# VectorE adds the gathered sums to the node rows in the third network's node pass

### Which function is being tuned?

```python
h = jnp.maximum(_layernorm(x, axis=-1), 0.0)
x = x + _L1_gnn_ref(h, ...)                 # second network: its sums per node are added to x
h = jnp.maximum(_layernorm(x, axis=-1), 0.0)            # h_init below
# third network, _L2_gnn_ref, aggr1 and aggr2 being the sums over a node's edges:
    h1 = jax.nn.relu(aggr1 + bias1 + h @ loop_w1)
    h2 = jax.nn.relu(aggr2 + bias2 + h1 @ loop_w2)
    v = h2 + h
    r = (v - mu) * jax.lax.rsqrt(var + LN_EPS) * ln_g + ln_b
x = x + r
h = jnp.maximum(_layernorm(x, axis=-1), 0.0)            # input of the fourth network
```

### Which lines change?

The function `join`, which computes X2 = X1 + G part 0, is taken from GpSimd's walk and put into VectorE's walk, directly ahead of `stats1`, with the same waits, operands and semaphore. GpSimd keeps the gathers and `add_bias`.

```diff
@@ block.gpsimd
-                def join(s, r):
-                    pool.wait_ge(xread[s % 2], arrived(s, 2))
-                    pool.wait_ge(got[s % RG], arrived(s, RG, KT))
-                    if s >= RX:
-                        pool.wait_ge(added, s - RX + 1)
-                    nc.gpsimd.tensor_tensor(X2[:, s % RX, :, :], X1[:, s % 2, :, :], G[:, s % RG, :, 0, :], ALU.add).then_inc(joined, 1)
-
-                walk(n, [(0, gather), (1, join), (4, add_bias)])
+                walk(n, [(0, gather), (4, add_bias)])
@@ block.vector
+                def join(s, r):
+                    dve.wait_ge(xread[s % 2], arrived(s, 2))
+                    dve.wait_ge(got[s % RG], arrived(s, RG, KT))
+                    if s >= RX:
+                        dve.wait_ge(added, s - RX + 1)
+                    nc.vector.tensor_tensor(X2[:, s % RX, :, :], X1[:, s % 2, :, :], G[:, s % RG, :, 0, :], ALU.add).then_inc(joined, 1)
+
                 walk(n, [(2, lambda s, r: n1.finish(nc, dve, s, s % 2)), (7, lambda s, r: n3.finish(nc, dve, s, s % 2)), (6, deviation),
-                         (1, stats1), (5, mix), (6, add)])
+                         (1, join), (1, stats1), (5, mix), (6, add)])
```

### Where does the old version spend its time?

One profiled execution on the slowest core, in us unless ns is written; L12 is line 12 of the kernel. 1 busy time (PEld: TensorE's weight loads), 2 busy tenths in 40 slices (PEclk: granted clock), 3 DMA queues, 4 the chain that ended last, 5 costly groups with the idle time before them and its releaser, 6 DMA issues. The chain is left out here.

```text
span 5206.0 us, 67323 instructions
## 1 busy us (share of the span) xinstructions
PE 3736.9 (72%) x16746; PEld 2877.5 (55%) x16746; DVE 3013.3 (58%) x8851; ACT 1528.7 (29%) x3721; POOL 2218.4 (43%) x2058
## 2 busy tenths in 40 slices
PE   4664788887865639999699995778422445579994
PEld 1333566656754428888588884555211234458873
DVE  7985766667752337666466664999622322235553
ACT  0220543336753412122011112444211000025553
POOL 0881445547742145443133325666366257730000
PEclk5885799997876769999899997888655778889995
DMA  4001344446631132221111115666344545520009
GB/s 168 2 2 3 102 125 131 131 127 182 183 107 39 61 105 65 64 63 51 46 32 36 36 30 176 223 224 228 114 137 135 176 132 143 141 64 0 0 12 285
DMA packets 400866, 530.90 MB, mean 102 GB/s; under 512 B 64425, under 2 KB 340468, under 8 KB 400570
## 3 DMA queue, kind: packets, MB, share of 16 engines
q1 hardware_dynamic: 317627, 303.73, 18.2%
q0 software_dynamic: 83072, 225.26, 16.1%
HBM read 322.78 MB, written 206.03 MB: 102 GB/s over the span
## 5 line engine op out<-in xcount | busy, mean ns | idle before, releaser
L1697 DVE SCALAR_TENSOR_TENSOR l2e_M<-psum,coef,l2e_M 128x256 f32<-128x256 f32 x1332 | 580.7, 479 | 291.5 <-PE psum L1601 264.1
L1601 PE MATMUL psum<-l2e_Bhigh,l2e_gThigh 128*128 128x512 f32 x1480 | 584.7, 395 | 21.2 <-DVE l2e_M L1697 21.2
L1601 PE MATMUL psum<-l2e_Blow,l2e_gThigh 128*128 128x512 f32 x1480 | 581.1, 393 | 0.0
L1601 PE MATMUL psum<-l2e_Bhigh,l2e_gTlow 128*128 128x512 f32 x1480 | 580.1, 392 | 0.0
L1562 POOL TENSOR_TENSOR l2e_Mlow<-l2e_M,l2e_Mhigh 128x512 fp32r<-128x512 f32 x74 | 95.4, 1289 | 661.3 <-ACT l2e_Mhigh L1650 661.3
L2151 PE MATMUL psum<-ne_H 128*128 128x257 f32 x592 | 202.0, 515 | 206.9 <-DVE ne_H L2134 203.1
L1025 PE MATMUL psum<-l_W,l_aggT 128*128 128x256 f32 x1184 | 325.5, 398 | 0.0
L1601 PEld LDWEIGHTS psum<-l2e_Bhigh,l2e_gThigh 128*128 128x128 f32 x1480 | 280.8, 190 | 80.7 <-DVE l2e_M L1697 24.1
L1601 PEld LDWEIGHTS psum<-l2e_Bhigh,l2e_gTlow 128*128 128x128 f32 x1480 | 280.4, 189 | 59.6
L1601 PEld LDWEIGHTS psum<-l2e_Blow,l2e_gThigh 128*128 128x128 f32 x1480 | 280.6, 190 | 56.1
L1633 ACT ACTIVATE l2e_gThigh<-psum 128x512 fp32r<-128x512 f32 x74 | 44.3, 599 | 897.5 <-PE psum L1577 897.5
(11 more groups left out here) (417 smaller groups left out, 9658.4 us busy)
## 6 DMA issues: line engine op xcount, KB each, us to landing
sums<-R SPq DMA_DIRECT2D x148, 256.0 KB
node_sums<-zero SPq DMA_DIRECT2D x1, 18944.0 KB
na_X<-in_x SPq DMA_DIRECT2D x37, 512.0 KB, 4.8
x<-na_X SPq DMA_DIRECT2D x37, 512.0 KB, 3.7
node_sums<-l2e_res SPq DMA_DIRECT2D x74, 256.0 KB, 2.1
nd_X<-x SPq DMA_DIRECT2D x37, 512.0 KB, 5.4
x<-nd_X SPq DMA_DIRECT2D x37, 512.0 KB, 5.2
h<-nd_H SPq DMA_DIRECT2D x37, 512.0 KB, 6.0
```

The lines of the kernel that those rows point to most:

```text
L1601: ins = nc.tensor.matmul(C.bank[1 + (i + 2 * par) % 4][:, :], gT[x][:, par, 2 * j + h, :], B[y][:, h, 2 * p:2 * p + 2, :].rearrange("p b d ...
L1697: ins = nc.vector.scalar_tensor_tensor(out=out, in0=bank, scalar=c, in1=out, op0=ALU.mult, op1=ALU.add)
```

### How long did it take before?

| what | value |
|---|---|
| median of 3 runs | 5204.19 us (5199.8 to 5207.51) |
| the profiled execution's own time | 5208.84 us |
| its span in the profile | 5206.0 us |
| busy share of the span: TensorE, VectorE, ScalarE, GpSimd | 72%, 58%, 29%, 43% |
| the node pass of the third network in the span | about 3165 to 3710 us |
| granted TensorE clock, mean of the execution | 0.821 |

### Did it help?

The kernel now needs 0.89% more time.

The kernel got slower: 5250.56 us (5247.22 to 5254.02) against 5205.03 us for the kernel before in the same series. The ratio is 1.0089, with a 95% interval of 1.0071 to 1.0106.

The account below looks back on a forecast made before the run. VectorE was taken to bound the pass. Per step, 1.19 us for the join less 0.15 and 2.1 at line 507 gave about -1.0 us, some -33 us over 37 steps: 5171 us, range 5150 to 5203 us.

Parts of the forecast that it names:

- VectorE bounds the pass, so its time counts in full: In the pass, VectorE is busy 97.77 of 100 us, so every microsecond added or removed there counts in full.
- The join adds 1.19 us: On VectorE, the added tensor_tensor of 1024 elements costs +1.19 us a step, taken alone +44 us.
- While GpSimd adds two tensors, a two-input VectorE instruction stands, and single-input statistics don't: At line 507, waits on GpSimd's additions explain 0.59 and 2.19 us; without the join 0.15 and 2.1 us are saved.
- can start when the last gather ends, 3412.67, and the last line 1895 instruction, 3413.03: GpSimd's bias addition then runs to about 3415.4 beneath the statistics of X3; the second line 507 saves 2.1 us.
- The strongest way to the other side: Bias addition precedes the fourth line 1895 instruction, which stands 2.35 us: +0.7 to +0.85 us a step, about 5233 us.
- The 13% given to a slower kernel: For the whole kernel, the chance of being slower by over 0.2%, given as 0.13.

### Why was the prediction wrong?

The prediction was 5171 us, faster by 0.6%. The kernel took 5250.56 us, slower by 0.9%. The main cause is where GpSimd's bias addition now falls. It starts the moment the last gather of a step has ended on GpSimd, while VectorE is in the middle of its four scaled additions into X3 (line 1895), and VectorE stands for it for 2.70 us a step. With the changed kernel's bias addition left out, the time is 5163.26 us: where it stands, it costs 87.3 us. In the kernel before it cost 66.9 us (5204.45 against 5137.57 us without it). The difference of 20.4 us, with the join's own net price of 25.7 us, is the whole loss of 46.1 us.

Point by point:

- *VectorE bounds the pass, so its time counts in full.* Right. It was busy for 97.8% of the stretch before and 97.0% after. With the bias addition left out, the step fell to 13.1 us in the changed kernel and to 12.1 in the kernel before, so TensorE, with about 11.5 us a step, held neither.
- *The join adds 1.19 us.* Right: 1.19 us, 1.22 from start to start. The join on GpSimd had made the first line 507 (four elements of the norm's bias) stand for 0.25 us, so the net price is about 1.0 us a step: 25.7 us over the pass, ramps included, by two kernels that both leave the bias addition out (5163.26 and 5137.57 us). The Trainium skill, page "GPSIMD Engine Reference", section "Key points", calls VectorE about twice as fast for elementwise work; the trace agrees, with 1.19 us against 2.35 us for this addition.
- *While GpSimd adds two tensors, a two-input VectorE instruction stands, and single-input statistics don't.* Right, and both line 507 instructions fell to 0.16 us once no GpSimd addition lay beside them. In the kernel before, statistics took the same 1.41 us beneath an addition as elsewhere. The Trainium skill, page "SBUF — State Buffer", section "SBUF: two separate sides", says that VectorE and GpSimd share a pair of ports as an exclusive lock, which a VectorE instruction with two SBUF inputs needs. The timeline of after bears out that it is SBUF inputs that count. Line 1873 adds a PSUM and an SBUF operand, and isn't slowed by a GpSimd addition that starts 0.48 us into it. Line 1875, with two SBUF inputs and normally 1.23 us, is:

```profile
3686.93 1.19 DVE L1873 TENSOR_TENSOR nd_V<-psum,nd_G 128x1024 f32<-128x1024 f32 x1
3687.41 2.36 POOL L1795 TENSOR_TENSOR nd_X<-nd_X,nd_b 128x1024 f32<-128x1024 f32 x1 [6.73 <-ACT nd_E L513]
3688.16 2.70 DVE L1875 SCALAR_TENSOR_TENSOR nd_V<-nd_V,nd_E 128x1024 f32<-128x1024 f32 x1
```

- *The bias addition "can start when the last gather ends, 3412.67, and the last line 1895 instruction, 3413.03" (times of the trace before), and then lies beneath the statistics.* This is the step that failed. Nothing in the changed program makes the addition wait for the second of these ends, 0.36 us later than the first, and the prediction named nothing that would. In the changed kernel it was recorded as starting 0.01 us after the last gather's end, and VectorE's third instruction of line 1895, which had begun 0.52 us earlier, was the one that stood. What had kept the two apart before was the join. It waits for a finished `add` and stood ahead of the bias addition in GpSimd's order, so it held that back as well. The change took this guard away with it. With a wait for a finished `add` put ahead of the bias addition, the kernel took 5169.37 us. That this lies within 2 us of the forecast's 5171 is luck in part. Its step fell by 0.79 us (14.13 to 13.34), not by 1.0, in part because the addition starts only 0.52 us after the add that it waits for, so that the first line 507 stood for nearly as long as before (0.56 us against 0.59). The rest came from the start of the pass, which filled 6.6 us sooner than in the kernel before and whose first step took 7.7 us instead of 11.2. The prediction had no such gain in its sum.
- *The strongest way to the other side: the standstill moves onto line 1895, 5233 us.* This is what happened, on the third instruction rather than the fourth, and its loss of 29 us was some 17 us too small. It let line 507 give back about 0.5 us a step more than the new standstill costs. By starts, the new standstill cost 2.69 us and line 507 gave back 2.27, so 0.42 us were lost there on top of the join. The prediction's own figures don't give its 0.5 either: a full 2.35 us of standstill against line 507's 0.43 + 2.03 us leaves 0.1. The 13% given to a slower kernel was too little for a case that turned on 0.4 us of order.

### What carries over to other kernels?

An instruction that leaves an engine takes its waits with it, and what stood behind it in that engine's order may have been held in place by them alone: write down where each remaining instruction can now start before summing durations. Where VectorE bounds a stage and GpSimd adds in SBUF beside it, place that addition by a wait beneath VectorE's single-input work; here one such wait was worth 81 us (5250.56 to 5169.37 us). And when a forecast holds only if an instruction comes some tenths of a microsecond late, the other order deserves about as much chance as the wanted one.

### What did the runs show of the hardware?

- Which of the two stands couldn't be read from the recorded starts. The bias addition was recorded from 3406.55 us, and VectorE's instruction, on record from 3406.03 us and 0.48 us long when undisturbed, still stood, for 2.70 us in all, 0.33 us more than the addition's 2.37 us. The gather recorded before the addition doesn't explain it: in the kernel before, a gather overlapped the same instruction (3411.66 to 3412.67 us), which took its 0.48 us. What lets the addition win although it is recorded as the later one stays open.
- The Trainium skill, page "SBUF — State Buffer", section "SBUF: two separate sides", says that the shared pair is held for the whole instruction. For GpSimd's two-input additions the traces agree, within 0.35 us (2.37 us recorded, 2.70 us of standstill). For a one-input operation of 2.80 us, a constant 0 added to X2 in place of the bias row, they don't: VectorE was kept for 1.39 us and then ran a two-input instruction in 0.47 us beside it. Late in the pass of the same run, a line 1875 that starts 0.75 us after such an operation loses only about 0.15 us (1.37 against 1.22), although the operation goes on for 2 us:

```profile
3642.40 2.77 POOL L1795 TENSOR_SCALAR nd_X<-nd_X 128x1024 f32<-128x1024 f32 x1 [2.25 <-ACT nd_E L513]
3643.15 1.37 DVE L1875 SCALAR_TENSOR_TENSOR nd_V<-nd_V,nd_E 128x1024 f32<-128x1024 f32 x1
```
